# Moving expert weights, V evictions and four FFN units in a sandwich of a scan layer and a mixture-of-experts layer

**Profiler page.** The page is one execution under the profiler, slowest core; times in us unless marked ns, Lnnn a source line. Parts: engine busy times, 40 slices in busy tenths (PEclk is TensorE's granted clock), DMA queues, the critical chain, the costliest instruction groups (busy, mean ns, idle before and its releaser), DMA issues. The chain is left out here.

```text
span 1497.2 us, 13142 instructions
## 1 busy us (share of the span) xinstructions
PE 1263.3 (84%) x4248; PEld 747.8 (50%) x4248; DVE 1170.8 (78%) x1906; ACT 528.0 (35%) x1196; POOL 174.0 (12%) x77
## 2 busy tenths in 40 slices
PE   5978688763898779697999899599997797999997
PEld 2454233332445446354665555465554474666664
DVE  5888999988999978859899999869999775610011
ACT  3877110100113255467432223221223554332332
POOL 0000144410222200000011111001221100000000
PEclk9998899986999999799999999799999898999999
DMA  6003111010211120700223231212111103332221
GB/s 225 1 8 140 71 57 56 28 56 0 99 57 46 40 104 22 267 21 29 71 84 99 85 99 56 84 71 98 44 55 42 56 1 121 142 129 70 85 70 70
DMA packets 54389, 110.79 MB, mean 74 GB/s; under 512 B 4785, under 2 KB 40114, under 8 KB 52274
## 3 DMA queue, kind: packets, MB, share of 16 engines
q1 hardware_dynamic: 54322, 109.97, 20.6%
HBM read 81.64 MB, written 28.31 MB: 73 GB/s over the span
## 5 line engine op out<-in xcount | busy, mean ns | idle before, releaser
L760 PE MATMUL ps<-kz 128*128 128x256 f32 x1024 | 245.8, 384 | 18.8 <-ACT kz L1089 14.2
L760 PEld LDWEIGHTS ps<-kz 128*128 128x128 f32 x1024 | 195.8, 192 | 103.3 <-issue 62.5
L746 PE MATMUL ps<-kz 128*128 128x512 f32 x512 | 245.6, 603 | 0.3 <-DVE small L1909 0.3
L638 PE MATMUL ps<-wshare,uT 128*128 128x512 f32 x512 | 225.8, 594 | 0.0
L1089 ACT ACTIVATE kz<-ps,small 128x512 f32<-128x512 f32 x128 | 87.3, 685 | 280.0 <-PE ps L746 279.8
L638 PEld LDWEIGHTS ps<-wshare,uT 128*128 128x128 f32 x512 | 95.4, 191 | 108.7 <-issue 108.7
L558 PE MATMUL ps<-wshare,xnT 128*128 128x512 f32 x256 | 119.9, 612 | 30.0 <-ACT ps L837 29.9
L1148 POOL TENSOR_TENSOR work<-work 128x1024 f32<-128x1024 f32 x28 | 66.9, 2391 | 620.3 <-DVE work L1610 372.5
L746 PEld LDWEIGHTS ps<-kz 128*128 128x128 f32 x512 | 99.3, 195 | 79.3 <-issue 73.1
L990 ACT ACTIVATE kz<-ps 128x128 f32<-128x128 f32 x128 | 33.7, 278 | 288.6 <-PE ps L629 288.6
L1921 DVE TENSOR_TENSOR kz<-ps,b_s 128x256 f32<-128x256 f32 x16 | 6.3, 413 | 135.9 <-PE ps L760 135.9
(11 more groups left out here) (292 smaller groups left out, 2037.4 us busy)
## 6 DMA issues: line engine op xcount, KB each, us to landing
kz<-in_w SPq DMA_DIRECT2D x128, 256.0 KB, 2.9
kap_d<-kz SPq DMA_DIRECT2D x26, 512.0 KB, 2.7
kz<-kap_d SPq DMA_DIRECT2D x26, 512.0 KB, 3.3
kz<-in_x SPq DMA_DIRECT2D x3, 2048.0 KB, 8.0
v_d<-kz SPq DMA_DIRECT2D x4, 1024.0 KB, 4.4
wshare<-in_wq SPq DMA_DIRECT2D x2, 2048.0 KB, 7.6
coef<-in_x SPq DMA_DIRECT2D x2, 2048.0 KB, 7.9
work<-v_d SPq DMA_DIRECT2D x3, 1024.0 KB, 7.0
```

Source lines behind the costliest of these rows:

```text
L638: t = mm(ps[:, 2 * (j % 2) + c, :], uT3[:, k, j * P:(j + 1) * P], wq_s[:, k, c, :], start=(k == 0), stop=(k == KI - 1))
L746: t = mm(ps[:, 4 + i % 2, :], w1_r[r][:, k, (f % 2) * P:(f % 2 + 1) * P], x2T[:, k, n * 512:(n + 1) * 512], start=(k == 0), stop=(k == KM ...
L760: t = mm(ps[:, 6 + q // 2, (q % 2) * DM:(q % 2 + 1) * DM], hbuf(i)[:, q * P:(q + 1) * P], w2_r[r][:, f % 2, :], start=(f == 0 and q % 2 == ...
```

**Timings so far.**

- median of 3 runs: 1499.26 us (1498.65 to 1499.3)
- profiled execution, its own time: 1499.28 us
- its span in the trace: 1497.2 us
- TensorE matmul busy: 1263.3 us (84%)
- VectorE busy: 1170.8 us (78%)
- ScalarE busy: 528.0 us (35%)
- GpSimd busy: 174.0 us (12%)

**Reference program.**

```python
# scan layer, B=2, S=2048, DM=256, DI=512, H=32
xn = x * rsqrt(mean(x * x) + 1e-6) * rms_w
z, K, V = split(xn @ in_proj_W.T + in_proj_b)
u = silu(conv1d(V, conv_w, 4 taps, one filter a channel) + conv_b)
dyn = u @ dyn_W.T + dyn_b              # and eight more small projections of u, "heads"
...                                    # per head: rotation A11, A12, gates beta, vp, u_gate
Sr = rotate(S, A11, A12); S = Sr + beta * (v - sum(k * Sr)) * k     # scan over tokens
y = sum(Q * S); y = groupnorm(y) * silu(z) + D * u
x1 = x + layernorm(x_normed + y @ out_W.T)

# FFN layer, E=8, K=2, F=1024
x2 = layernorm(x1)
top, idx = top_k(mean_tokens(x2) @ Wr, 2); w = softmax(top)
out = x1 + layernorm(sum_k w[k] * (gelu(x2 @ W1[idx[k]] + b1) @ W2[idx[k]] + b2))
```

**Patch.** Batch 1's convolution: the first tap of block 0 moves from VectorE to ScalarE, where it stands ahead of the copies of the turned x2 of batch 0. The other taps of block 0 run tap by tap over the four channel groups, as in the other blocks, and the expert weights of batch 0 are made after the first of these three rounds and no longer after the whole block.

Batch 0's ScalarE list: the fixed steps and the key's bias stand behind the third silu; the copies of the turned x and the V evictions for batch 1 are dealt out in another way between the steps of the heads.

FFN units of batch 0: units 54 to 56 move ahead of the turned ends of batch 1, unit 57 stands between the two turns, and 58 to 63 stay behind them. Three units move behind the first key, and one gelu ahead of the squares in the second half of the heads. In the heads of both batches VectorE reads four of the eight tiles of head projections earlier.

```diff
-UNITS = [15] + [15 + 12 * i // 5 for i in range(L - 1)] + [54]
+UNITS = [15] + [15 + 12 * i // 5 for i in range(L - 1)] + [57]
...
 # TensorE, turn_ends
                 for o in range(2):
+                    if b > 0 and o:
+                        experts(b - 1, UNITS[L], UNITS[L] + 1)
                     pe.wait_ge(end_ready, b * 2 + o + 1)
...
 # TensorE, main list
                     clean_banks(b)
-                    experts(b - 1, UM, UH)
+                    experts(b - 1, UM, US)
                     pe.wait_ge(xnp_loaded, 16)
                 key(b, 0)
                 token_u(b, 0, L - 1)
+                if b > 0:
+                    experts(b - 1, US, UH)
...
                 turn_ends(b)
                 if b > 0:
-                    experts(b - 1, UNITS[L], NF)
+                    experts(b - 1, UNITS[L] + 1, NF)
...
 # ScalarE, values_and_u (batch 0)
-                if b == 0:
-                    act.wait_ge(consts_loaded, 16 * 7)
-                    fixed_steps()
-                key_bias(b, 0)
                 root_ahead(1)
                 silu_u(1)
                 root_ahead(2)
                 silu_u(2)
+                act.wait_ge(consts_loaded, 16 * 7)
+                fixed_steps()
+                key_bias(b, 0)
                 silu_u(3)
...
 # ScalarE, taps_and_u (batch 1); taps(b, n) is now a function of its own
-                taps(1)
+                taps(b, 1)
...
 # ScalarE, heads
                     elif b == 0:
-                        turned_ahead()
+                        turned_ahead(6, 8)
                         v_ahead(0, 2)
+                    elif h == 1:
+                        experts(b - 1, UM, UM + 1)
...
                         key_bias(b, 0)
-                        experts(b - 1, UM, US)
+                        experts(b - 1, UM + 1, US)
                     elif b == 0 and h == 0:
-                        x_ahead(5, 9)
+                        x_ahead(5, 12)
                     elif b == 0:
-                        v_ahead(2, 4)
+                        v_ahead(2, 6)
...
-                    if b == 0 and h == 0:
-                        x_ahead(9, 12)
-                    elif b == 0:
-                        v_ahead(4, 6)
...
                     elif h == 0:
                         x_ahead(12, L)
+                        turned_ahead(0, 6)
                     else:
-                        v_ahead(6, 9)
+                        v_ahead(6, 10)
...
 # ScalarE, gates_and_norms
                 block_root(6, slice(12, L))
+                if b + 1 < B:
+                    act.wait_ge(y2_ready, b * NV + NV)
+                    taps(b + 1, 0)
                 for j in range(L):
...
 # VectorE, convolution
-                    if b > 0:
-                        t = mark(tsc(acc(0, g), vbuf[g][:, 3:7, :], coeff(g, 3), col[:, C_CB + g:C_CB + g + 1], MUL, ADD))
-                    for k in (2, 1, 0):
+                    for k in (2, 1, 0) if b == 0 else ():
...
                 if b == 0:
                     x_ahead(0)
-                else:
-                    expert_weights(b - 1)
-                for n in range(1, NCH):
+                for n in range(1 if b == 0 else 0, NCH):
...
+                        if n == 0 and k == 2:
+                            expert_weights(b - 1)
...
 # VectorE, heads_half
                 link(tt(T(2), sa(2), sa(3), ADD))
+                tile(0)
+                tile(1)
                 dve.wait_ge(rope_loaded, b * 16 + 16)
                 tt(T(3), T(2), T(14), ADD).then_inc(hd_vec, 1)
-                tile(0)
-                tile(1)
...
                 tile(5)
+                tile(6)
+                tile(7)
                 dve.wait_ge(hd_act, a0 + 7)
...
-                tile(6)
-                tile(7)
```

More of the change, by code:

```diff
@@ L881, in x_ahead, with turned_ahead @@
                     af(x_p[:, j], x_p[:, j], ACT.Identity, scale=t2[:, j:j + 1], bias=t0[:, j:j + 1]).then_inc(xnp_ready, 1)
-            def turned_ahead():
-                for i in range(2 * NCH):
+            def turned_ahead(first, last):
+                for i in range(first, last):
                     n, k = i // 2, i % 2
@@ L894, in v_ahead, with taps @@
                     af(v_p(i), ps[:, 4 + i % 4, :], ACT.Identity, bias=col[:, C_BV + g:C_BV + g + 1]).then_inc(vp_done, 1)
-            def taps_and_u(b):
[L897 to L903, removed]
+            def taps(b, n):
+                for g in range(KI):
+                    act.wait_ge(vp_loaded[g], 16)
+                    af(uT3[:, g, n * 512:(n + 1) * 512].rearrange("p (j c) -> p j c", c=P),
+                       vbuf[g][:, 3 + 4 * n:7 + 4 * n, :], ACT.Identity,
+                       scale=col[:, C_CW + 4 * g + 3:C_CW + 4 * g + 4], bias=col[:, C_CB + g:C_CB + g + 1]
+                       ).then_inc(tap1_ready, 1)
+            def taps_and_u(b):
                 def silu_u(n):
@@ L909, in silu_u @@
                         af(ug, ug, ACT.Silu).then_inc(u_ready, 1)
-                taps(1)
+                taps(b, 1)
                 experts(b - 1, 0, 2)
-                taps(2)
+                taps(b, 2)
                 silu_u(0)
                 experts(b - 1, 2, UF)
-                taps(3)
+                taps(b, 3)
                 silu_u(1)
@@ L1119, in _ @@
                 if b == 0:
-                    v_ahead(9, NV)
+                    v_ahead(10, NV)
                 if b > 0:
@@ L1295, in convolution @@
                     else:
-                        dve.wait_ge(tap1_ready, KI * n)
+                        dve.wait_ge(tap1_ready, KI * (n + 1))
                     done = [n_chain[0]] * KI
```

**Estimate beforehand.** Where the change acts, it took the kernel as a TensorE–VectorE handoff through long dependent chains, VectorE's waits going straight into time. Terms of 12 to 13, 7, perhaps 2 and 4 us sum to about 26: 1473 us, range 1464 to 1483.

**After the run.** The edit saved 2.2% of the run time.

The changed kernel takes 1466.19 us (1464.71 to 1467.96, 4 runs) against 1499.28 us (1498.65 to 1501.43, 4 runs) of the kernel before: the ratio is 0.9782, 95% interval 0.9769 to 0.9794, or 33 us less.

What follows compares the result with a forecast made beforehand.

Steps and rivals of the forecast that it cites:

- the largest term: Batch 1's turned ends: four FFN units fewer behind them let the query end before the scan does; 12 to 13 us.
- Batch 1's start: Start of batch 1: first tap on ScalarE, expert weights made after 4 of 16 convolution steps; 7 us of 9.2 us waiting.
- The prediction's reserve for the landing of the expert's data: Batch 1's start: less than 9.2 us gained, since gelus and table loads must move and the expert's own weights have landed.
- Perhaps 2: Tiles moved in front of the wait for the rope table, and units behind the first key: perhaps 2 us more.
- V evictions in batch 0's heads: Batch 0's heads: VectorE's 4.1 us wait for squares behind turned x and V evictions on ScalarE; moved into pauses, 4 us.
- The way in which it could have ended slower: Taps ahead of x2's turns wait for V's load, ScalarE's longer runs delay heads, gaps too full: 1504 us; slower 0.03.

**Why the prediction was right, and which of its steps missed.**

The prediction gave 1473 us and 26 us of gain; the kernel gained 33 us. The direction and the largest term were right; one term was missing, one was too small and one was empty.

- **The main cause: four FFN units no longer stand between the end of batch 1's scan and VectorE's copy of the turned starts.** Forecast 12 to 13 us, measured 14.2 us (the stage from the last product of the chunk ends to that copy went from 54.7 to 40.5 us). With these units alone put back, the kernel took 1480.92 us and the stage 54.9 us. TensorE's stretch of units went from 37.2 us for ten to 24.1 us for six, 13.0 us; the second turn of the ends took 1.66 us and not 2.79 us, at a granted clock of 0.87 and not 0.50, after TensorE had run a unit just ahead of it. This last 1.1 us was in part luck: of the six traces with a unit between the turns, the second turn took 1.50 to 1.66 us in five, but 2.73 us at 0.52 in the sixth, where the stage took 41.2 us. The query was to end before the scan; it ended at 975.1, 0.9 us after it, and cost VectorE a wait of 0.32 us. The three units cost nothing in their new place: TensorE's wait of 12.1 us there became 1.8 us.
- **Batch 1's start.** The step was the place of the expert weights and was right, but the size of 7 us was too small; it measured 10.8 us. From the choice of experts to the weights VectorE took 16.7 us before and 8.1 us after, 8.6 us. The other 2.2 us came from what the sum had left out, TensorE's clock. With a wait of 0.8 us ahead of them and not 9.2 us, TensorE's first two up products ran at a granted clock of 1.00 and not 0.57, in 3.69 and not 6.42 us; but ScalarE had to wait for the expert's bias and to load a table before its first gelu, so that the second gelu ended only 0.7 us sooner after the weights. The other 1.5 us lie in the last down product ahead of the head projection: 1.99 us after a wait of 0.67 us, and before 3.48 us after a wait of 2.81 us. With the weights alone put back behind the block, 8.0 of the 10.8 us were lost. With the first tap alone put back on VectorE, 3.2 to 4.0 us were lost at the first head tile and 1.2 to 1.9 us further on. The prediction's reserve for the landing of the expert's data was real: a wait of 1.3 us on ScalarE, which hid most of what the faster up products gained.
- **"Perhaps 2" for the tiles ahead of the rope table and the units behind the first key: the step failed.** The stage from the first head tile to the chunk ends went from 304.9 to 305.1 us. In batch 0 the wait for the rope table fell from 1.69 to 0.60 us, but VectorE then waited 2.19 and not 1.22 us for ScalarE's logarithm; in batch 1 the wait for the table, 1.93 us, went, that for the logarithm rose from 1.00 to 2.15 us, and one of 0.66 us for a head projection is new. So the wait moved on to the logarithm and the projection, 2.9 us in all before and 2.8 us after in either batch. VectorE's wait for the second key stayed, 4.73 us before and 4.89 after. The key did start earlier, 1.1 us after VectorE had freed the place that it is written to, and no longer 2.8 us; but without the units TensorE stood waiting for 2.07 us ahead of it, and ran it at a granted clock of 0.68 and not 1.00, in 5.40 and not 3.60 us. In two other kernels, with the weights and with the tap put back, it was granted 1.00 there, the key took 3.70 us, and VectorE waited 3.2 us. No run undid these moves alone.
- **V evictions in batch 0's heads.** Forecast 4 us, measured 4.6 us. With ScalarE's old order alone put back, VectorE waited 4.51 us for the squares again and the stage was back at its old 91.6 us.
- **The missing term.** The sum had nothing for the fixed steps moved behind the third silu of batch 0. VectorE waited 4.47 us for a root that stood behind them on ScalarE: three small functions, two table loads of 1.28 us and the key's bias, 4.4 us together; after the change it waited 0.27 us. With this alone put back the wait was 4.46 us. The Trainium skill, page "ScalarE: Activation LUTs", section "What ACT_TABLE_LOAD costs", gives about 1283 ns for such a load, and the trace agrees, 1.28 us.
- **The way in which it could have ended slower** did not come: the taps on ScalarE ahead of the copies of x2 ran without a wait for V, from 597.16 to 600.09 us, and the copies began at 602.60, when TensorE's first turned x2 was there.

The terms add up: 14.2 + 10.8 + 4.6 + 3.4 = 33.0 us, and 0.5 us from the stage between; 2.2 us are lost, 2.0 of them in the two last stages, which the change leaves alone. That makes the 31.3 us of the two spans.

**What to carry to other kernels.**

Look for filler work that stands between the end of one engine's chain and the start of the next, beside an idle gap just ahead of it: moving the filler into the gap is worth its whole duration, until the other engine's chain becomes the limit, here with 0.3 us left after four units. List for every instruction that a diff moves what stood behind it on its own engine, small constants included: six short instructions on ScalarE held VectorE for 4.2 us. Look also at the place that the filler leaves: where TensorE then stands idle, its clock can take back what the earlier start gives, here 1.8 us of work for 1.7 us. Where several waits end close together, shortening one brings nothing, and runs that undo one part are then better sized by the length of their stage in the trace than by their times.

**What the runs showed of the hardware.**

The granted clock made small moves larger. After a wait of 0.8 us for the weights TensorE kept 1.00 (2.4 GHz) and ran two up products in 3.7 us, in all five traces with that wait; after waits of 2.4, 6.1 and 9.2 us it was granted 0.57, 0.55 and 0.57 over the stretch, so mostly the lower of its two levels (1.2 GHz), and took 6.39, 6.65 and 6.42 us. So 1.6 us more of waiting went with 2.7 us more of work. The Trainium skill, page "TensorE: Matmul & The Clock Gate", section "What's actually happening", says that the array runs at 1.2 GHz when idle and at 2.4 GHz when busy, and these rows agree.

The length of a wait alone does not tell the clock behind it: after the same wait of 3.0 us ahead of the last turns of y of batch 0, TensorE was granted 1.00 in five of the eight traces and 0.50 in three, 2.05 against 3.78 us of work. Some 3 us of difference between traces of the same kernel begin there, about as much as the smaller parts of this change are worth.
